# Target mask added to the bias tiles by GpSimd instead of by TensorE, in a four-layer attention kernel

### What does this kernel compute?

```python
# layer 1, self-attention, 16 heads of 8 features, 256 queries, 256 keys
attn = jnp.einsum('bhqd,bhkd->bhqk', q, k) / TEMP
attn = attn + bias                                    # fside, by head, query and key
attn = jnp.where(mask[:, None, :, :], -jnp.inf, attn) # the target mask, by query and key
attn = jax.nn.softmax(attn, axis=-1)
out = jnp.einsum('bhqk,bhkd->bhqd', attn, v)
# layer 0: causal self-attention and attention to the context, both with lengths
# layer 1: also attention to the context with a second bias; feed-forward of 512
# layer 2: attention of 8 heads, then s = silu(s @ A.T) + u_t over 256 steps
# layer 3: for both attentions
scores = scores * mask - (1.0 - mask) * NEG           # causal x padding, and padding
```

### What does the change do?

TensorE no longer writes the mask. GpSimd turns the mask into a float32 tile of 0 and -1e30 at the start, and adds it in place to the eight 128 x 1024 parts of the self-attention's bias, four after the norm that it takes as sixth and four after the eighth. After the seventh it also makes the last layer's two masks, in four instructions that VectorE had before. The steps "load_mask" and "masks3" of VectorE are gone, and the strings of orders and fillers are new; the string that says which engine copies the turned probabilities is the same.

```diff
+MASKS3_AFTER = 7
+MASK_ADDED_AFTER = (6, 8)
...
-        self.masked = mask == "target"
+        self.masked = False
...
-    return ["find_rows", "turn C CT", "project k l0c", "project v l0c", "load_mask", "project k l1c", "project v l1c"] \
+    return ["find_rows", "turn C CT", "project k l0c", "project v l0c", "project k l1c", "project v l1c"] \
         + ["l2_ln_base", "apply l2_ln_base", "turn CM CMT", "project k l2a", "project v l2a"] \
-        + ["masks3", "mod", "mod_out"] * first
+        + ["mod", "mod_out"] * first
...
             pool.wait_ge(consts_made, CONSTS_MADE)
+            pool.wait_ge(loaded["masks"], 16)
+            for s in range(TILES):
+                pool.tensor_scalar(mask_rows[:, s, :], target_mask[:, s * S:(s + 1) * S], MASKED, None, ALU.mult)\
+                    .then_inc(masks_ready, 1)
...
                     pool.tensor_tensor(rstd[st.lane][:, :], variance[st.lane][:, :], minus_half[:, :], ALU.pow)\
                         .then_inc(sig[f"step_done{st.lane}"], 1)
+                    taken += 1
+                    if ph == 1 and taken in MASK_ADDED_AFTER:
+                        first = TILES * 4 // len(MASK_ADDED_AFTER) * MASK_ADDED_AFTER.index(taken)
+                        for part in range(first, first + TILES * 4 // len(MASK_ADDED_AFTER)):
+                            s, m = part // 4, part % 4
+                            pool.wait_ge(loaded[f"bias0{s}"], 16)
+                            sums = pair_bias[0, s][:, m, :].rearrange("p (h k) -> p h k", h=4)
+                            pool.tensor_tensor(sums, sums, mask_rows[:, s, :].unsqueeze(1).to_broadcast([P, 4, S]), ALU.add)\
+                                .then_inc(mask_added, 1)
+                    if taken == MASKS3_AFTER:
...
+                        pool.tensor_copy(added3[:, 0, :], mask3_in[:, :])
+                        pool.tensor_scalar(added3[:, 1, :], causal_own, 0.0, None, ALU.is_equal).then_inc(eps_added, 2)
...
+                        pool.tensor_tensor(added3[:, 1, :], added3[:, 1, :], added3[:, 0, :], ALU.mult).then_inc(eps_added, 1)
...
+                        pool.tensor_scalar(added3[:, :, :], added3[:, :, :], -MASKED, MASKED, ALU.mult, ALU.add).then_inc(masks3_ready, 1)
...
-                masked = a.masked
-                if masked:
-                    for bank in range(LANES_BANK):
-                        pe.matmul(scores[:, bank, :].rearrange("p (v k) -> p v k", v=2), ident16[:, :],
-                                  target[:, s, :].unsqueeze(1).to_broadcast([P, 2, S]),
-                                  start=True, stop=False, skip_group_check=True)
...
-                    if a.bias is not None:
+                    if a is L1S:
+                        need(f"bias{a.bias}{s}")
+                        dve.wait_ge(mask_added, 4 * s + m + 1)
+                    elif a.bias is not None:
                         need(f"bias{a.bias}{s}")
...
+                    else:
+                        dve.wait_ge(masks3_ready, 1)
```

More of the change, by code:

```diff
@@ L182 @@
           ("project q l3s", 1): [("target", 0)],
-          ("masks3", 0): [("lengths l0c", 0)],
           ("l2_u", 0): [("mod_out", 0)],
@@ L608 @@
 FILLS1 = (
-    "01001//1a01a/ //ab/ 1a///a a/// /a/00b0/0 /0// a/// /b1// 0a11a000/1/b/ a/b/0/ab /// /1b//a 0//0/0 /"
-    "/0/ 00b//1b/ b/// 01/1/1/01 //01/ 010///1 /01//1 1///0 ///a /0// /// /// //1/ 0/// 11///b /1/0/ 00//"
-    "/ //1/ /// 0110010101010100101//10/ 1/// 1/// ///0")
+    "01001//1a01a/ //ab/ 1a/// a/// /a/00b0/0 /0// a/// /b1// 0a11a000/1// a/b/0/b /// /1b//a 0//0/0 //0/"
+    " 00b//1b/ b/// 01/1/1/01 //01/ 010///1 /01//1 1///0 ///a /0// /// /// //1/ 0/// 11///b /1/0/ 00/// /"
+    "/1/ /// 0110010101010100101//10/ 1/// 1/// ///0")
 PAIRS1 = "0101011010101010001010111010000101010110"
@@ L619 @@
 KEPT3 = "DDDADDDA"
-TAKE_TENSOR1 = "100100201104011001001100000100301010110000000010000331010011011000100212201011410021200300002112010132111010001100140110001010121210220021010000000000000100002001100030000101"
-TAKE_SCALAR1 = "1000000033001102201100022000040201000520000111011000010000000000000002050000100000000301002000022006455030010055000100533020004000000001221000001000040000002000020022220022011022210003000033000000101111110113111131111100000000000000000500000003"
-TAKE_VECTOR1 = "005400200111101111001111000001000000001110044133020100000000000000055000000000022220032220122111211111120100001040000111103000000101110011000000111300000000222201220100000000000101111111122222010333022222220101000000000008000003000004000102222102002"
@@ L623 @@
-TAKE_TENSOR3 = "000012201120110200110220000030101001011"
-TAKE_SCALAR3 = "00000040000002000030000000000000002000001003"
-TAKE_VECTOR3 = "0002222222201110002000000011100000050000000001"
+TAKE_TENSOR1 = "100100201004011200300100000100300010110000000010000331010011011000110233123060110011010001010100100132111001101002500110111010021010111020010000000000000100002001000031100101"
+TAKE_SCALAR1 = "1000000033302002100000001210403001000533010111011003000000000000000002004030000000000010030000000888000023280005000000443000000020010002221000001000000001000100001022110022011300100000010000100030001133112041111131111100000000000000000500000003000000000000001"
@@ L626 @@
+TAKE_VECTOR1 = "005400000111101111120000000010000000011100444102201000000000000070000000000020100001111122211201110010002000040000111100201000101110011000000111112220003022203330200000022011022011110001111100333023222220101000000000008000500000004000102221102002"
+TAKE_TENSOR3 = "000012201120110210110201000002101101011"
+TAKE_SCALAR3 = "000000400000020000300000000000000020000010002"
+TAKE_VECTOR3 = "0002222222201111002200000011100000000020100001111"
 FILLERS1 = (
-    "0060016013032000001000000003010000002000000000000000252000604000000000000000000000000000000200000000"
@@ L628 @@
-    "0000000000010000000000000000000000000000000000000000000000000000000000000001020100000310370002000000"
-    "000000000061243")
+    "0060016004001000000000000003000000000000000000000000251000503000000000000000000000000000000000000000"
+    "0000000000000000000000000000000000000000000000000000000000000000000000000001010100000300250101000000"
+    "000000000071142")
 FILLERS3 = (
-    "000003300100000000000000001004231020000000000000008201")
+    "000002300000000000000000000006220030000000000000007201")
@@ L658, in build @@
         target_mask = sb("target_mask", [P, TILES * S], U8)
-        target = sb("target", [P, TILES, S], BF16)
+        mask_rows = sb("mask_rows", [P, TILES, S])
         width = {k: sum(n for _, n in v) for k, v in WEIGHTS.items()}
@@ L764, in build @@
         root_ready = sem("root_ready")
+        mask_added = sem("mask_added")
+        masks_ready, masks3_ready = sem("masks_ready"), sem("masks3_ready")
         side_bias_ready = sem("side_bias_ready")
@@ L872, in _ @@
             pool.wait_ge(consts_made, CONSTS_MADE)
+            pool.wait_ge(loaded["masks"], 16)
+            for s in range(TILES):
+                pool.tensor_scalar(mask_rows[:, s, :], target_mask[:, s * S:(s + 1) * S], MASKED, None, ALU.mult)\
+                    .then_inc(masks_ready, 1)
             pool.wait_ge(loaded["rows"], 16)
             pool.tensor_tensor(row("l1_bo2"), row("l1_bo2"), row("l1_b1"), ALU.add).then_inc(side_bias_ready, 1)
-            norms = 0
+            norms = taken = 0
             for ph, plan in ((1, PLAN1), (3, PLAN3)):
@@ L889, in _ @@
                         .then_inc(sig[f"step_done{st.lane}"], 1)
+                    taken += 1
[8 more added lines that the diff above has]
+                    if taken == MASKS3_AFTER:
+                        for lane in range(TILES):
+                            pool.wait_ge(sig[f"step_done{lane}"], plan.done["lengths l0c", lane].k if ("lengths l0c", lane) in plan.done else 0)
+                        pool.wait_ge(loaded["masks3"], 4 * 16)
+                        pool.tensor_copy(added3[:, 0, :], mask3_in[:, :])
+                        pool.tensor_scalar(added3[:, 1, :], causal_own, 0.0, None, ALU.is_equal).then_inc(eps_added, 2)
+                        norms += 2
+                        pool.wait_ge(eps_added, norms)
+                        pool.tensor_tensor(added3[:, 1, :], added3[:, 1, :], added3[:, 0, :], ALU.mult).then_inc(eps_added, 1)
+                        norms += 1
+                        pool.wait_ge(eps_added, norms)
+                        pool.tensor_scalar(added3[:, :, :], added3[:, :, :], -MASKED, MASKED, ALU.mult, ALU.add).then_inc(masks3_ready, 1)
         warm_bank = {b: scores[:, b, P:P + FILLER] for b in range(LANES_BANK)} | {
@@ L949, in core_scores @@
                                   ident16[rows_of, h:h + 1].to_broadcast([ROW_TILE, P]),
-                                  length_mask[a.lengths][rows_of, 0:seen], start=(v == 0 and not masked), stop=False,
+                                  length_mask[a.lengths][rows_of, 0:seen], start=(v == 0), stop=False,
                                   skip_group_check=True)
```

(2 more changed lines are left out.)

### What did one profiled run look like?

How to read it: one execution, slowest core, us unless ns; L and a number is a source line. 1 busy time by engine, 2 the same in 40 slices (tenths; PEclk the granted TensorE clock), 3 DMA queues, 4 the chain that set the end, 5 groups by cost and what they waited for, 6 DMA issues and landing times.

```text
span 209.1 us, 5533 instructions; the slowest of 8 cores (207.9 to 209.1 us)
## 1 busy us (share of the span) xinstructions
PE 180.7 (86%) x1921; PEld 123.7 (59%) x1921; DVE 143.8 (69%) x639; ACT 147.6 (71%) x527; POOL 21.1 (10%) x62
## 2 busy tenths in 40 slices
PE   7999899889889979999989877799699998798870
PEld 3566566456656766676657464465399676456550
DVE  0376897679997996867688868896340597466432
ACT  3169995079988996999998531887189599249920
POOL 8000112000111101000000242101100000100011
PEclk9999999999999999999999999999999999999999
DMA  5999999999200000000000000000000000000000
GB/s 104 302 297 252 238 224 304 354 339 343 97 2 3 0 5 0 3 0 5 2 3 3 0 2 0 2 3 5 0 0 3 0 0 3 2 0 3 2 0 24
DMA packets 3488, 15.30 MB, mean 73 GB/s; under 512 B 640, under 2 KB 2176, under 8 KB 2560
## 3 DMA queue, kind: packets, MB, share of 16 engines
q1 hardware_dynamic: 3456, 14.90, 24.5%
HBM read 14.83 MB, written 0.07 MB: 71 GB/s over the span
## 4 chain that ended last, share of the span: by engine, by line
PE 44%; DVE 22%; ACT 18%; issue 9%; POOL 5%; POOLq 0%; DVEq 0%; ACTq 0%
ACT probs L1265 13%; PE turned L973 8%; PE scores L954 8%; PE chain_ps L1015 6%; DVE probs L1362 6%; PE mixed L993 5%; PE turned L898 4%; ACT probs_t L1277 4%; POOL rstd L888 3%; PE scores L1015 2%; DVE stats L1386 2%; DVE X L1413 2%; PE scores L1148 2%; PE turned L1150 2%; PE scores L939 2%
## 5 line engine op out<-in xcount | busy, mean ns | idle before, releaser
L1265 ACT ACTIVATE probs<-probs,minus_max 128x256 f32<-128x256 f32 (+1 forms) x176 | 85.6, 490 | 19.0 <-DVE minus_max L1362 18.9
L973 PE MATMUL turned<-ident_in,probs 128*128 128x128 f32 x336 | 49.3, 279 | 3.9 <-ACT probs L1265 2.3
L973 PEld LDWEIGHTS turned<-ident_in,probs 128*128 128x128 f32 x336 | 36.4, 141 | 14.2 <-issue 9.4
L1277 ACT ACTIVATE probs_t<-turned 128x512 f32<-128x512 f32 (+1 forms) x62 | 33.7, 562 | 2.6 <-PE turned L973 2.4
L1265 ACT ACTIVATION_READ_ACCUMULATOR probs<-probs,minus_max 128x1 f32 x176 | 33.8, 192 | 0.0
L898 PE MATMUL turned<-filler 128*128 128x384 bf16 x117 | 27.8, 351 | 1.2 <-POOL filler L859 1.2
L1362 DVE CUSTOM_DVE_ANT_0 probs<-scores,bias 128x256 f32<-128x256 f32 x64 | 23.5, 419 | 5.6 <-PE scores L954 5.5
L884 POOL TENSOR_TENSOR variance<-moments,eps 128x1 f32<-128x1 f32 x21 | 4.0, 192 | 166.2 <-DVE moments L1388 166.2
L1373 DVE COPY probs_t<-turned 128x512 f32<-128x512 f32 (+1 forms) x26 | 17.6, 677 | 2.7 <-PE turned L973 2.5
L1362 DVE CUSTOM_DVE_ANT_0 probs<-scores,zeros 128x256 f32<-128x256 f32 x48 | 17.6, 417 | 2.1 <-PE scores L954 2.1
L898 PEld LDWEIGHTS turned<-filler 128*128 128x128 bf16 x117 | 11.9, 106 | 8.4 <-issue 3.7
(11 more groups left out here) (227 smaller groups left out, 278.3 us busy)
## 6 DMA issues: line engine op xcount, KB each, us to landing
bias<-in_bias SPq DMA_DIRECT2D x4, 2048.0 KB, 31.4
w_l<-in_w_l SPq DMA_DIRECT2D x2, 1024.0 KB, 14.0
rows<-in_rows SPq DMA_DIRECT2D x1, 1728.0 KB, 15.8
rows<-in_rows SPq DMA_DIRECT2D x1, 448.0 KB, 6.6
w_l<-in_w_l SPq DMA_DIRECT2D x1, 384.0 KB, 14.7
w_l<-in_early SPq DMA_DIRECT2D x1, 320.0 KB, 5.2
w_l<-in_early SPq DMA_DIRECT2D x1, 192.0 KB, 3.5
w<-in_w SPq DMA_DIRECT2D x1, 192.0 KB, 17.4
```

What stands on the lines that cost most here:

```text
L973: last = pe.transpose(turned[:, half, q * S + c * P:q * S + (c + 1) * P], probs[gi % 2][:, 2 * half + q, c * P:(c + 1) * P], ident[:, :])
L1265: last = act.activation(out, out, ACT.Exp, bias=minus_max_of(a, s, m, slice(pos, pos + 1)), scale=-1.0, accum_out=sums[s][:, head(a, m, po ...
L1277: act.activation(kept_part(probs_t[gi % 2][:, part * 512:(part + 1) * 512], a, s), kept_part(turned[:, part, :], a, s), ACT.Copy).then_inc ...
```

### How fast was the old version?

| | before |
|---|---|
| median of 3 runs | 210.94 us (210.70 to 211.28) |
| the profiled execution, its own time | 210.94 us |
| its span on the slowest core | 209.1 us |
| TensorE busy | 180.7 us (86%) |
| ScalarE busy | 147.6 us (71%) |
| VectorE busy | 143.8 us (69%) |
| GpSimd busy | 21.1 us (10%) |
| granted TensorE clock, by core | 0.994 to 0.999 |
| chain that ended last, by engine | PE 44%, DVE 22%, ACT 18%, issue 9%, POOL 5% |

### What did the forecast say?

The prediction took ScalarE, busy 21.81 of 23.3 us in the second layer's self-attention, to set the limit. It summed 210.9 - 1.3 - 0.4 - 0.3 + 0.6 to 209.3 us, with a range of 207.6 to 211.6 us.

### What happened to the run time?

Change in run time: +6.4%.

The changed kernel took 224.32 us (223.87 to 225.29, 4 runs) against 210.82 us for the kernel before beside it: a ratio of 1.0643, with a 95% interval of 1.0599 to 1.0687. It is 13.5 us slower.

What follows compares the result with a forecast made beforehand.

Steps and rivals of the forecast that it cites:

- the price of GpSimd's work: GpSimd's two groups of four mask additions, after the sixth and eighth norms: 0.6 us taken back in the sum.
- The length of an addition: One GpSimd addition of 1024 columns: about 2.3 us as an estimate, a group of four 9.2 us.
- The overrun: After the sixth norm, the first group outlasts GpSimd's 8.51 us idle gap by about 0.7 us, delaying the seventh norm.
- The matmuls taken off TensorE: Second layer's self-attention: about 3.4 us of mask matmuls go, about 1.3 us gained, as ScalarE has only 1.5 us idle.
- The rest of the gain: Last layer's masks and mask loads taken off VectorE, 0.4 us gained; new orders and fillers, 0.3 us.
- The sum itself: Whole kernel: 210.9 - 1.3 - 0.4 - 0.3 + 0.6, given as 209.3 us.
- The strongest way to the slow side: First group lasts 18 us, holds the seventh norm back about 9 us, perhaps half hidden: near 214 us; slower 0.18.

### Why was the prediction wrong?

The prediction said 209.3 us, faster; the kernel takes 224.3 us, 13.5 us slower than before. The main cause is that GpSimd's eight wide additions hold up VectorE. With the additions cut to one column, which leaves out nearly all of the mask, and nothing else of the change undone, the kernel took 210.82 us, the time of the kernel before (ratio 1.0005). With the additions alone put into the kernel before, it took 226.88 us for 210.65.

**The step that failed: the price of GpSimd's work.** The prediction took back 0.6 us for it, as the time by which a group of additions would overrun the seventh norm; it put the additions' effect on VectorE at nothing in its sum. The length of an addition was right: 2.3 us forecast, 2.37 measured. The overrun did not come: GpSimd stood idle for 7.21 us before the seventh norm. What counts is what VectorE does meanwhile. Beside the additions an instruction of VectorE that reads two tensor operands from SBUF took as long as an addition: the applying of the norm 2.01 and 2.42 us for 0.35, the sum behind it 2.31 us twice for 0.29. Two with a single operand, from SBUF to SBUF, were held too: a comparison of 16 columns 1.09 us for 0.18 and a copy 2.08 us for 0.23. The excess of the six is 1.66 + 2.02 + 0.91 + 2.07 + 2.02 + 1.85 = 10.5 us. Nearly all of it reached the end: both groups start right behind a norm, where the lane's next matmuls wait for just these instructions, and the chain of work that ended last passes through all of the six but the comparison. With each addition in four pieces of 0.7 us the kernel took 213.33 us. With memsets of the same total length in their place it took 212.26 us, and the applying of the norm 0.35 us. The Trainium skill has the rule in "SBUF — State Buffer", under "Who interferes with whom": VectorE and GpSimd share a pair of ports, held for a whole instruction, and an instruction of VectorE with two SBUF inputs contends with a GpSimd instruction that reads SBUF, not with one that only writes. These two runs agree with it.

**A second term was missing: TensorE's clock.** While VectorE was held, TensorE was idle 4 us of the 10 beside the first group of additions and 6 of 10 beside the second, and the granted clock fell to 0.80 and 0.63 in those stretches, that is, to the lower of its two levels, 1.2 GHz, for part of them. A set of scores behind it took 2.0 us for 1.1. With 51 filler matmuls in the gaps the clock stayed at 0.99 and more, and the time was 221.19 us, a ratio of 1.050 in place of 1.064, so the clock cost about 3.0 us and the held instructions about 10.5 us of the 13.5. That the excess counted in the trace is 10.5 us too supports this split, though the match to the tenth is luck: one of the six lies off the chain.

**The matmuls taken off TensorE: nearly right.** The prediction counted 1.3 of the 3.4 us, because ScalarE was busy 21.8 of 23.3 us there. With the mask matmuls alone left out of the kernel before, it took 209.51 us for 210.53, a gain of 1.0 us.

**The rest of the gain: wrong in sign.** The prediction counted 0.7 us for the masks made by GpSimd and for the new orders. The whole change with its additions cut down comes out even with before, so these parts give back the 1.0 us of the matmuls. The sixth and the eighth norm are 17.4 us apart there for 15.2, but the new orders also put 1.5 us more of ScalarE's work between them, so the traces do not say where the time goes. Whether the new orders or the last layer's masks do it was not tried alone and stays open.

**The sum itself.** The prediction's own terms, 1.3, 0.4 and 0.3 us gained and 0.6 us lost from 210.9 us, add up to 209.5 us and not to 209.3. The slip is small beside the miss.

**The strongest way to the slow side** that the prediction named was additions twice as long beside a VectorE that reads the same memory, with 214 us and a chance of 0.18 for all slower results. It had the two engines right and the direction wrong: the additions kept their length, and VectorE waited. So the time lies 10 us beyond even that case.

### What carries over to other kernels?

Before work is given to an idle GpSimd, look at what VectorE does in the same stretch: a GpSimd instruction that reads SBUF can cost each VectorE instruction with two SBUF inputs beside it up to its whole length, and where these stand right behind a norm, the chain pays. If such work must go there, cut it into short instructions: over the same kernel with additions of one column, 32 of 0.7 us cost 2.5 us where 8 of 2.4 us cost 13.5. Or put it where VectorE reads from the banks, since such instructions kept their times; this was not tried. A gain on an engine is bounded by the idle time of the engine that sets the pace in that stage: 3.4 us of matmuls beside a ScalarE with 1.5 us of slack were worth 1.0 us.

### What did the runs show of the hardware?

- A copy of VectorE from SBUF to SBUF was held by memsets of GpSimd too, which read nothing: 1.39 us beside them for 0.23 alone, while an instruction with two operands took its 0.35 us. The Trainium skill has it in "SBUF — State Buffer", under "Who interferes with whom", that a copy in a mode that uses two ports contends with GpSimd; the 1.39 us agree with that, though no run here shows the mode.
- Between back-to-back additions VectorE did not get ahead of the next one: the sum issued right after the applying of the norm took 2.31 us again, about a whole addition.
- Not every GpSimd instruction that reads SBUF held VectorE up. In the changed kernel the seventh norm was applied inside the time of a GpSimd comparison of 256 columns, and took its 0.35 us (80.98 to 81.33 us inside 80.58 to 81.45). It was the same in the kernels with one-column additions, pieces, fillers and memsets. What differs from the wide additions is not shown.
- VectorE's busy time in the page contains such holding: it rose by 8.9 us although it had less to do. An instruction whose mean rises (the applying of norms, 584 ns for 349) is the sign to look for.
- "TensorE: Matmul & The Clock Gate" in the Trainium skill, section "What's actually happening", says that the array runs at 1.2 or 2.4 GHz by how busy it has lately been. The trace agrees: the granted clock fell beside gaps of 2.9 to 3.8 us, and with fillers in them it did not.
